# A fifth probability buffer, and values three units behind the scores, in an attention and mixture-of-experts layer

## The chip, the cores and the metric

One Trainium2 chip; the kernel runs on one of its cores. The metric is the device time of one execution in microseconds, the median of several runs. The engines are TensorE (PE; PEld is its weight load), VectorE (DVE), ScalarE (ACT), GpSimd (POOL) and SyncE (SP, which issues the DMAs). Each engine works through its own list of instructions in order; semaphores tie the lists together.

## What is computed

Input x has 2 batches of 2048 tokens with 512 features, in bf16. Cut to what matters:

```python
h = layernorm(x) * (1 + ca) + sa
x = x + ga * attention(h)          # 16 heads of 32 features, 4 groups of keys and values, causal
h = layernorm(x) * (1 + cb) + sb
x = x + gb * soft_moe(h)           # 16 experts, 128 slots each
# attention of one head:
p = softmax(where(causal, q @ k.T * scale, min))   # in f32
out = p @ v
```

The six modulation vectors come from a small product with a condition vector. Softmax subtracts each row's maximum; the kernel finds these maxima beforehand, from products of its own.

## The kernel before, in words

After a set-up, a loop runs over the two batches, and in each over four phases: layer norm and turning of x; projections and attention; residual, second layer norm and turning; experts and output. All engines meet at the end of a phase (`end_phase`, line 363).

**Units.** In attention the work of one head is cut into 20 units (`score_units`, line 59): for each of four blocks of 512 queries (j = 0 to 3) the key tiles up to the diagonal, two tiles of 128 keys a unit. A unit has 1024 columns, or 896 and 384 on the diagonal. A batch has UT = 320 units. Each unit passes four stations:

- TensorE, `scores(u)` (line 1575): the products of keys and queries, into one of two pairs of PSUM banks.
- ScalarE, `exp(u)` (line 826): the exponential, into slot u % 4 of `p32`, in f32. The upper 16 bits of each f32 value, read with a stride of two, are the high part `p_hi` (line 269).
- POOL (line 674) or VectorE (line 1187): the low half `p_lo = p32 - p_hi`, in fp16, into slot u % 4 of `p_lo`. `ON_POOL` (line 76) deals the units out by hand: up to head 13 POOL has seven of ten, VectorE units 2, 5 and 8 of ten; in the last two heads POOL has two of five, units 1 and 3.
- TensorE, `values(u)` (line 1594): 16 or fewer pairs of matmuls of `p_hi` and of `p_lo` with the values, summed in PSUM bank 4 over the units of one block.

**Order.** TensorE's step u (`attend`, line 1616) is: `scores(u + 2)`, which waits until `exp(u)` has freed the banks; two products for the row maxima of a head two further on (`score_rows`, line 1542; three banks in a ring, freed by VectorE's `take_maximum`, line 1160); `values(u - LAG)` with LAG = 2; and at some steps a transposition of maxima (`maxima_row`) or of finished outputs (`turn_quarter`). `exp(u)` waits for `scores(u)` and, for its slot, for `values(u - 4)`: `pv_done` starts at 4 (line 1503). VectorE's step u is its low half, if it has that unit, and then the two maxima (40 a head, none in the last two heads).

**Ends of a block and of a head.** When the last unit of a block has gone through `values`, ScalarE copies the sums out (`evacuate`, line 810), ahead of `exp(u)` of the unit that lies 2 + LAG behind (line 820). After a head's last block VectorE takes the reciprocal of the sums (`sums_inverse`, line 1173, 4 + LAG behind), and POOL adds and scales (`normalise`, line 653, two operations, 5 + LAG behind), each ahead of its low half at that place. In heads 4, 8 and 12 VectorE also splits the outputs of the finished group (`split_outputs`, line 1199, at steps 9 and 10), TensorE turns them (steps 11, 13, 15 and 17), and ScalarE copies them out.

**Residual.** During attention SP loads x again, 2 MB in one DMA, into `x_st` (line 480). In the next phase POOL waits for it once (line 685) and then adds tile after tile (`residual`, line 688): tiles 0 to 7 first, then tiles 8 to 15 between other work. SP issues the first expert loads at the start of that phase (line 516) and then the stores of x1.

**Memory.** `x_t` (line 249), the turned x, is read last by the projections, which end before `attend` begins. The place of `x_st` (line 310) in the next phase's plan overlaps `x_t`.

Of the kernel before, what the change touches and what calls it, by code (L numbers as in the profile page):

```python
# [14 lines left out]
F32 = mybir.dt.float32  # L15
BF16 = mybir.dt.bfloat16
FP16 = mybir.dt.float16
ALU = mybir.AluOpType
ACT = mybir.ActivationFunctionType
AX = mybir.AxisListType  # L20

P = 128
B, T, D = 2, 2048, 512
# [4 lines left out]
NT = T // P  # L28
# [3 lines left out]
E, S, HID = 16, 128, 128  # L32
NP = NT // 2
NCH = T // 512
LAG = 2
QC = T // 4
BANK = 512
ROPE_BASE = 1000000.0
# [2 lines left out]
SM_SCALE = DH ** -0.5  # L41
# [3 lines left out]
VW = 2 * DH + 1  # L45
# [23 lines left out]
NU = len(UNITS)  # L69
LAST = [max(k for k, u in enumerate(UNITS) if u[0] == j) for j in range(4)]  # L70
# [4 lines left out]
UT = H * NU  # L75
# [84 lines left out]
HT = NT // 2  # L160


def program(nc, x, wq, bq, wk, bk, wv, bv, wo, gamma, beta, mu, scale, w1, b1, w2, b2, cond, wmod, cos_tab, sin_tab, out):
# [5 lines left out]
    with keep:  # L169
# [3 lines left out]
        def sem(name):  # L173
            return keep.enter_context(nc.semaphore(name))

        ps = keep.enter_context(nc.psum_tensor("ps", [P, 8, BANK], F32))
# [68 lines left out]
        p32 = sb("p32", [P, 4, 2 * BANK], F32, ctx)  # L245
        p_lo = sb("p_lo", [P, 4, 2 * BANK], FP16, ctx)
        w_h = sb("w_h", [P, KT, NCOL + NROT], FP16, ctx)
        w_l = sb("w_l", [P, KT, NCOL + NROT], FP16, ctx)
        x_t = sb("x_t", [P, KT, T], BF16, ctx)
# [4 lines left out]
        v_stack = sb("v_stack", [P, HKV, NT, VW], FP16, ctx)  # L254
# [11 lines left out]
        o_sums = (o_sb[:, :, :], w_l[:, :, :].rearrange("p k n -> p (k n)").bitcast(F32)[:, 0:T].rearrange("p (t n) -> p t n", t=NT))  # L266
        o_h, o_l = (w_h[:, 2 * part:2 * part + 2, :].rearrange("p k n -> p (k n)")[:, 0:T].rearrange("p (t n) -> p t n", t=NT) for part in range(2))

        p_hi = p32[:, :, :].bitcast(BF16)[:, :, 1:4 * BANK:2]
        ctx.close()  # L270


# [37 lines left out]
        x_st = xn_tl[:, :, :].rearrange("p k t -> p (k t)").bitcast(BF16).rearrange("p (t d) -> p t d", t=NT)  # L310
# [4 lines left out]

        ld_c, ld_small, ld_wmod, ld_mu, ld_x, ld_w, ld_xr, ld_parts, st_parts = (
            sem(n) for n in ("ld_c", "ld_small", "ld_wmod", "ld_mu", "ld_x", "ld_w", "ld_xr", "ld_parts", "st_parts"))
        ld_b2, b2_clear, b2_split = sem("ld_b2"), sem("b2_clear"), sem("b2_split")  # L320
        ld_tab, ld_k = sem("ld_tab"), sem("ld_k")
        ld_q = [sem(f"ld_q_{r}") for r in range(2)]
# [19 lines left out]
        s_ps, exp_done, lo_dve, lo_pool, pv_done = (sem(n) for n in ("s_ps", "exp_done", "lo_dve", "lo_pool", "pv_done"))  # L342
# [16 lines left out]
        def settle(eng):  # L359

            eng.sem_inc(settled, 1)

        def end_phase(eng, b, k):

            eng.drain().then_inc(phase_done, 1)
            eng.wait_ge(phase_done, b * (5 * N_PHASES) + 5 * (k + 1))
            settle(eng)
# [8 lines left out]
        def scores_of(k, w):  # L376

            return ps[:, 2 * (k % 2):2 * (k % 2) + 2, :].rearrange("p a n -> p (a n)")[:, 0:w]
# [25 lines left out]
        def _(sp):  # L404
            def load(dst, src, signal, **form):
                sp.dma_start(dst, src, **form).then_inc(signal, 16)
# [28 lines left out]
            with sp.Fori(0, B) as b:  # L435
# [41 lines left out]
                    if n == N_FIRST + NF // PER_CHUNK - 1:  # L477
                        maxima_stored(0)
                stack_chunk(*before)
                load(x_st, x[b].rearrange("(t p) d -> p t d", p=P), ld_xr)  # L480
                for g in range(HKV):
                    for h in range(G):
                        if g * G + h + AHEAD - 1 < H:
                            maxima_stored(g * G + h + AHEAD - 1)
                        if g + 2 < HKV:
# [5 lines left out]
                            sp.wait_ge(ld_q[g % 2], b * (6 * NCH * 16) + 3 * NCH * 16 + (h + 1) * 48)  # L491
                            settle(sp)
                end_phase(sp, b, 1)

                def fetch_mu(e):

# [59 lines left out]
                for c in range(NG):  # L556
                    for e in range(E):
                        u = b * (NG * E) + c * E + e
# [22 lines left out]
        def _(pool):  # L581
# [30 lines left out]
            for m in range(4 * KT):  # L612
                q, k = m // KT, m % KT
# [12 lines left out]
            with pool.Fori(0, B) as b:  # L626
# [38 lines left out]
                def attend():  # L665
                    for u in range(UT):
                        for n, j in ended(u - 5 - LAG):
                            if j == 3:
                                normalise(n)
                        if ON_POOL[u]:  # L670

                            w = width(UNITS[u % NU][1])
                            pool.wait_ge(exp_done, b * UT + u + 3)
                            pool.tensor_tensor(p_lo[:, u % 4, 0:w], p32[:, u % 4, 0:w], p_hi[:, u % 4, 0:w],  # L674
                                               ALU.subtract).then_inc(lo_pool, 1)
                    normalise(H - 1)

# [4 lines left out]
                    low_halves(n)  # L682
                attend()
                end_phase(pool, b, 1)
                pool.wait_ge(ld_xr, (b + 1) * 16)
                settle(pool)

                def residual(t):

                    pool.wait_ge(y_done, b * NT + t + 1)  # L690
                    pool.tensor_tensor(xf[:, t, :], y_st[:, t % 4, :], x_st[:, t, :], ALU.add).then_inc(x1_done, 1)

# [48 lines left out]
        def _(act):  # L741
# [8 lines left out]
            for m in range(4 * KT):  # L750

                q, k = m // KT, m % KT
# [15 lines left out]
            with act.Fori(0, B) as b:  # L768
# [40 lines left out]

                def evacuate(n, j):  # L810

                    act.wait_ge(pv_done, b * UT + n * NU + LAST[j] + 5)
                    if j == 0:
                        act.wait_ge(o_done, b * H + n + 1)
                    act.activation(o_un[n % 2][:, 4 * j:4 * j + 4, :], ps[:, 4, 0:4 * VW].rearrange("p (t n) -> p t n", t=4),
                                   ACT.Copy).then_inc(o_evac, 1)

                def attend():
                    for u in range(UT):
                        for n, j in ended(u - 2 - LAG):  # L820
                            evacuate(n, j)
                        w = width(UNITS[u % NU][1])
                        act.wait_ge(s_ps, b * UT + u + 1)

                        act.wait_ge(pv_done, b * UT + u + 1)
                        act.activation(p32[:, u % 4, 0:w], scores_of(u, w), ACT.Exp, scale=SM_SCALE).then_inc(exp_done, 1)  # L826
                        for kind, i in (ITEMS_AT[u - 1] if u else []):
                            if kind == "row":
                                maxima_row(i, RING_BANK[kind, i])
                            elif kind == "turn":  # L830
                                outputs_quarter(i // 4, i % 4, RING_BANK[kind, i])
                    evacuate(H - 1, 3)
# [123 lines left out]
                for t in range(E):  # L956
                    n, r = b * NT + t, t % 2
# [41 lines left out]
        def _(dve):  # L999
# [100 lines left out]
            with dve.Fori(0, B) as b:  # L1100
# [76 lines left out]
                def attend():  # L1177
                    for u in range(UT):
                        for n, j in ended(u - 4 - LAG):
                            if j == 3:  # L1180
                                sums_inverse(n)
                        n, k = divmod(u, NU)
                        if not ON_POOL[u]:

                            w = width(UNITS[k][1])
                            dve.wait_ge(exp_done, b * UT + u + 3)
                            dve.tensor_tensor(p_lo[:, u % 4, 0:w], p32[:, u % 4, 0:w], p_hi[:, u % 4, 0:w],  # L1187
                                              ALU.subtract).then_inc(lo_dve, 1)
                        for kind, i in ITEMS_AT[u]:
                            if kind == "unit":  # L1190
                                take_maximum(i)
                        if n and n % G == 0 and k in SPLIT_STEPS:
                            split_outputs(n // G - 1, SPLIT_STEPS.index(k))
                        if k == NU - 1 and n + AHEAD < H:
                            dve.wait_ge(a_max, b * NM + (n + 1) * NA)
                            maxima_row(n + AHEAD)
                    sums_inverse(H - 1)
# [18 lines left out]
                for h in range(AHEAD):  # L1216
                    for m, (i, p) in enumerate(FIRST_UNITS):
                        u = h * NF + m
# [176 lines left out]
                for t in range(E):  # L1395
                    n, r = b * NT + t, t % 2
# [62 lines left out]
        def _(pe):  # L1459
# [4 lines left out]
            for j in range(2):  # L1464
                for kd in range(KT):
                    at = (j * KT + kd) * B
                    for k in range(KT):
                        mm = pe.matmul(ps[:, 0, at:at + B], wmod_sb[:, k, j * D + kd * P:j * D + (kd + 1) * P], c_s[:, k, :],
                                       start=(k == 0), stop=(k == KT - 1))
# [30 lines left out]
                                   start=False, stop=True)  # L1500
            mm.then_inc(bias_ps, 1)

            pe.sem_inc(pv_done, 4)
            late_r, last_r = pe.alloc_register("late"), pe.alloc_register("last")
            with pe.Fori(0, B) as b:
                with pe.Fori(0, NT // 2) as i:
# [87 lines left out]
                def values(u):  # L1594
                    n, k = divmod(u, NU)
                    g = n // G
                    j, tiles = UNITS[k]
                    if k == 0 or UNITS[k - 1][0] != j:

                        pe.wait_ge(o_evac, (b * H + n) * 4 + j + 1)  # L1600
                    if ON_POOL[u]:
                        pe.wait_ge(lo_pool, pool_units(b, u) + 1)
                    else:
                        pe.wait_ge(lo_dve, dve_units(b, u) + 1)
                    at = 0
                    for kt, q0 in tiles:
                        for qt in range(q0 // P, 4):

                            for part in (p_hi, p_lo):
                                mm = pe.matmul(ps[:, 4, qt * VW:(qt + 1) * VW], part[:, u % 4, at:at + P], v_stack[:, g, kt, :],  # L1610
                                               start=(kt == 0 and qt == 0 and part is p_hi),
                                               stop=(kt == 4 * j + 3 and part is p_lo), skip_group_check=True)
                            at += P
                    mm.then_inc(pv_done, 1)

# [232 lines left out]
```

## Time and profile before

| | us |
|---|---|
| median of 3 runs | 2962.86 |
| lowest, highest | 2961.27, 2963.13 |
| the profiled execution, its own time | 2963.2 |
| span of that execution, first to last instruction | 2961.4 |
| mean granted TensorE clock in it | 0.917 |

Busy shares of the span: PE 84%, PEld 48%, DVE 63%, ACT 43%, POOL 46%. The profile is of one execution. Times in its rows count from the start of the span. A busy share is an average over phases with different limits, so the rows below take attention by heads, and one head by engine. "[0.42 <-ACT p L826]" behind a row means that the engine was idle for 0.42 us just before it, and what ended that. In a timeline, "x5" merges five instructions of the same line that follow each other, named by the form of the first.

### The profile page before, as it was taken

How to read it: one execution, taken by the hardware profiler on the slowest of the kernel's cores; microseconds unless marked ns; L12 is line 12 of the kernel's file. 1: busy time of each engine (PE TensorE's matmuls, PEld its weight loads, DVE VectorE, ACT ScalarE, POOL GpSimd, SP SyncE). 2: the span in 40 equal slices, each digit the busy share in tenths (PEclk: the TensorE clock that was granted, in tenths of full speed). 3: DMA queues.
4: the chain of work that ended last, by engine and by line, in shares of the span. 5: the costliest groups of instructions: out<-in, count | busy, mean ns of one | idle time of the engine just before them, and what ended most of it. 6: DMA issues, size and time to landing. Idle time of an engine off the chain costs nothing.

```text
span 2961.4 us, 57985 instructions
## 1 busy us (share of the span) xinstructions
PE 2479.0 (84%) x20992; PEld 1420.2 (48%) x21016; DVE 1854.1 (63%) x2787; ACT 1278.8 (43%) x1834; POOL 1355.3 (46%) x896
## 2 busy tenths in 40 slices
PE   5688888888717999999956888888874499999998
PEld 3544555555403555554423455555551255555544
DVE  2658999998684333334535899999977633333363
ACT  1223665566435444442213165665562534444321
POOL 0246888887651000005633488878875200000375
PEclk9599999999857999999977999999997599999999
DMA  4322000000101222223442200000001012221343
GB/s 168 124 84 87 13 13 13 7 2 2 43 26 47 72 75 75 75 74 95 153 136 72 83 22 13 18 7 2 2 2 68 25 68 75 75 75 68 97 138 112
DMA packets 110845, 178.32 MB, mean 60 GB/s; under 512 B 15813, under 2 KB 61894, under 8 KB 108774
## 3 DMA queue, kind: packets, MB, share of 16 engines
q1 hardware_dynamic: 110278, 170.38, 17.5%
q8 instruction: 178, 2.92, 0.4%
q10 hardware_dynamic: 288, 4.19, 0.3%
q14 instruction: 101, 0.83, 0.1%
HBM read 109.39 MB, written 65.01 MB: 59 GB/s over the span
## 4 chain that ended last, share of the span: by engine, by line
PE 48%; POOL 25%; issue 16%; DVE 7%; ACT 2%; DMA 1%; DVEq 1%; POOLq 0%; SPq 0%; ACTq 0%
POOL p_lo L674 20%; PE ps L1704 12%; PE ps L1727 11%; PE ps L1768 4%; PE ps L1771 4%; PE ps L1769 4%; PE ps L1717 2%; PE ps L1537 2%; PE ps L1677 1%; PE ps L1475 1%; POOL xf L697 1%; PE ps L1745 1%; PE ps L1546 1%; DVE row_max L1165 1%; POOL cos L659 1%
## 5 line engine op out<-in xcount | busy, mean ns | idle before, releaser
L674 POOL TENSOR_TENSOR p_lo<-p 128x1024 f16<-128x1024 f32 (+2 forms) x424 | 777.1, 1855 | 172.9 <-ACT p L826 171.5
L826 ACT ACTIVATE p<-ps 128x1024 f32<-128x1024 f32 (+2 forms) x640 | 569.5, 895 | 334.6 <-PE ps L1610 331.4
L1165 DVE TENSOR_REDUCE row_max<-ps 128x1 f32<-128x512 f32 (+2 forms) x1120 | 609.8, 599 | 76.6 <-PE ps L1549 44.4
L734 POOL TENSOR_TENSOR o_th<-o_th,token_max 128x512 f32<-128x512 f32 x128 | 189.8, 1508 | 931.3 <-ACT token_max L971 838.1
L1546 PE MATMUL ps<-k_stack,q_stack 96*128 96x512 f16 (+3 forms) x1280 | 392.1, 358 | 88.7 <-DVE row_max L1165 68.1
L1610 PE MATMUL ps<-v_stack,p 128*128 128x65 f16 x4352 | 365.5, 197 | 48.1 <-POOL p_lo L674 46.9
L1588 PE MATMUL ps<-q_stack,k_stack 97*128 97x512 f16 (+3 forms) x1280 | 373.2, 362 | 35.6 <-ACT p L826 30.3
L1610 PEld LDWEIGHTS ps<-v_stack,p 128*128 128x128 bf16 x4352 | 316.5, 100 | 105.8 <-POOL p_lo L674 65.0
L1610 PE MATMUL ps<-v_stack,p_lo 128*128 128x65 f16 x4352 | 364.1, 197 | 0.0
L1704 PE MATMUL ps<-xn_th,mu_ring 128*128 128x512 f16 x1024 | 327.4, 388 | 11.7 <-ACT o_th L921 7.6
L1187 DVE TENSOR_TENSOR p_lo<-p 128x1024 f16<-128x1024 f32 (+1 forms) x216 | 313.7, 1457 | 29.5 <-ACT p L826 29.5
L1355 DVE TENSOR_REDUCE half_max<-l_st 128x1 f32<-128x1024 f32 x64 | 78.1, 1220 | 398.0 <-ACT l_st L916 398.0
L1727 PE MATMUL ps<-xln_h,o_tl 128*128 128x512 f16 x1024 | 320.2, 379 | 0.0
L1610 PEld LDWEIGHTS ps<-v_stack,p_lo 128*128 128x128 f16 x4352 | 302.9, 100 | 21.5 <-issue 3.9
L1546 PEld LDWEIGHTS ps<-k_stack,q_stack 96*128 96x128 f16 x1280 | 121.5, 99 | 268.6 <-DVE row_max L1165 152.2
L1425 DVE TENSOR_TENSOR o_tl<-o_th 128x512 f16<-128x512 f32 x128 | 160.6, 1267 | 93.6 <-ACT o_th L951 84.0
L1704 PE MATMUL ps<-xn_tl,mu_ring 128*128 128x512 f16 x512 | 198.1, 387 | 0.0
L1727 PE MATMUL ps<-xln_l,o_tl 128*128 128x512 f16 x512 | 194.0, 379 | 0.0
L1769 PE MATMUL ps<-so_l,o_th 128*128 128x512 f16 x512 | 194.0, 379 | 0.0
L1768 PE MATMUL ps<-so_h,o_th 128*128 128x512 f16 x512 | 193.7, 378 | 0.0
L1771 PE MATMUL ps<-so_h,o_tl 128*128 128x512 f16 x512 | 192.9, 377 | 0.0
L951 ACT ACTIVATE o_th<-o_th 128x512 f32<-128x512 f32 x128 | 79.0, 628 | 231.1 <-POOL o_th L734 231.1
(237 smaller groups left out, 4066.5 us busy)
## 6 DMA issues: line engine op xcount, KB each, us to landing
logits_scratch<-l_st SPq DMA_DIRECT2D x64, 512.0 KB, 4.2
o_th<-logits_scratch SPq DMA_DIRECT2D x128, 256.0 KB, 3.0
w_sb<-in_L_ffn_W_dram SPq DMA_DIRECT2D x64, 256.0 KB, 2.8
q_stack<-qk_scratch SPq DMA_DIRECT2D x96, 128.0 KB, 2.9
qk_scratch<-o_tl SPq DMA_DIRECT2D x40, 256.0 KB, 2.2
mu_ring<-mu_scratch SPq DMA_DIRECT2D x32, 256.0 KB, 5.0
x_scratch<-xf SPq DMA_DIRECT2D x32, 256.0 KB, 2.0
xn_th<-x_scratch SPq DMA_DIRECT2D x8, 1024.0 KB, 8.2
```

The lines of the kernel that those rows point to most:

```text
L674: pool.tensor_tensor(p_lo[:, u % 4, 0:w], p32[:, u % 4, 0:w], p_hi[:, u % 4, 0:w], ALU.subtract).then_inc(lo_pool, 1)
L826: act.activation(p32[:, u % 4, 0:w], scores_of(u, w), ACT.Exp, scale=SM_SCALE).then_inc(exp_done, 1)
L1165: dve.reduce_max(row_max[:, (w // NA + AHEAD) % 2, i, p:p + 1], ps[:, RING_BANK["unit", w], 0:cols], AX.X).then_inc(a_max, 1)
L1187: dve.tensor_tensor(p_lo[:, u % 4, 0:w], p32[:, u % 4, 0:w], p_hi[:, u % 4, 0:w], ALU.subtract).then_inc(lo_dve, 1)
L1546: mm = pe.matmul(ps[:, bank, 0:w], q_stack[0:SROWS, g % 2, h, i * P:(i + 1) * P], k_stack[0:SROWS, g, p * BANK:p * BANK + w], start=True, ...
L1588: mm = pe.matmul(ps[:, bank, col:col + QC - q0], k_stack[:, g, kt * P:(kt + 1) * P], q_stack[:, g % 2, h, j * QC + q0:(j + 1) * QC], start ...
L1610: mm = pe.matmul(ps[:, 4, qt * VW:(qt + 1) * VW], part[:, u % 4, at:at + P], v_stack[:, g, kt, :], start=(kt == 0 and qt == 0 and part is ...
L1704: mm = pe.matmul(ps[:, q, :], mu_ring[:, t % 3, left, k, :], right[:, k, q * BANK:(q + 1) * BANK], start=(m == 0), stop=(m == 3 * KT - 1))
L1727: mm = pe.matmul(ps[:, 6, :], num_t[:, r, left, a, :], (xln_h, xln_l)[right][:, a, :], start=(a == 0 and left == right), stop=(a == NT - 1 ...
L1768: pe.matmul(ps[:, t % NB, :], c_hi[:, r, at], so_h[:, e, :], start=(e == 0), stop=False)
L1769: pe.matmul(ps[:, t % NB, :], c_hi[:, r, at], so_l[:, e, :], start=False, stop=False)
L1771: pe.matmul(ps[:, t % NB, :], c_lo[:, r, at], so_h[:, e, :], start=False, stop=(e == E - 1))
```

## The change

The values follow the scores by three units instead of two, and a fifth slot for `p32` and `p_lo` is laid into the part of `x_t` that no longer has a reader in attention. That part overlaps the second half of `x_st`, so x is loaded again in two halves: the first where the whole was, the second after attention has ended, and POOL waits for each half ahead of its first tile. All places that are counted from LAG move by one unit.

```diff
-LAG = 2
+LAG = 3
+UR = 5
...
-        p_hi = p32[:, :, :].bitcast(BF16)[:, :, 1:4 * BANK:2]
+        spare = x_t[:, :, :].rearrange("p k t -> p (k t)")[:, 5 * 2 * BANK:8 * 2 * BANK]
+        p32_r = [p32[:, r] for r in range(4)] + [spare[:, 0:4 * BANK].bitcast(F32)]
+        p_lo_r = [p_lo[:, r] for r in range(4)] + [spare[:, 4 * BANK:6 * BANK].bitcast(FP16)]
+        p_hi_r = [p.bitcast(BF16)[:, 1:4 * BANK:2] for p in p32_r]
...
+        ld_xr = [sem(f"ld_xr_{r}") for r in range(2)]
...
-                load(x_st, x[b].rearrange("(t p) d -> p t d", p=P), ld_xr)
+                load(x_st[:, 0:HT], x[b, 0:HT * P].rearrange("(t p) d -> p t d", p=P), ld_xr[0])
...
                 end_phase(sp, b, 1)
+                load(x_st[:, HT:NT], x[b, HT * P:T].rearrange("(t p) d -> p t d", p=P), ld_xr[1])
...
-                            pool.tensor_tensor(p_lo[:, u % 4, 0:w], p32[:, u % 4, 0:w], p_hi[:, u % 4, 0:w],
+                            pool.tensor_tensor(p_lo_r[u % UR][:, 0:w], p32_r[u % UR][:, 0:w], p_hi_r[u % UR][:, 0:w],
...
-                pool.wait_ge(ld_xr, (b + 1) * 16)
-                settle(pool)
...
                 def residual(t):
+                    if t % HT == 0:
+                        pool.wait_ge(ld_xr[t // HT], (b + 1) * 16)
+                        settle(pool)
...
-                    act.wait_ge(pv_done, b * UT + n * NU + LAST[j] + 5)
+                    act.wait_ge(pv_done, b * UT + n * NU + LAST[j] + UR + 1)
...
-                        act.activation(p32[:, u % 4, 0:w], scores_of(u, w), ACT.Exp, scale=SM_SCALE).then_inc(exp_done, 1)
+                        act.activation(p32_r[u % UR][:, 0:w], scores_of(u, w), ACT.Exp, scale=SM_SCALE).then_inc(exp_done, 1)
...
-                            dve.tensor_tensor(p_lo[:, u % 4, 0:w], p32[:, u % 4, 0:w], p_hi[:, u % 4, 0:w],
+                            dve.tensor_tensor(p_lo_r[u % UR][:, 0:w], p32_r[u % UR][:, 0:w], p_hi_r[u % UR][:, 0:w],
...
-            pe.sem_inc(pv_done, 4)
+            pe.sem_inc(pv_done, UR)
...
-                            for part in (p_hi, p_lo):
-                                mm = pe.matmul(ps[:, 4, qt * VW:(qt + 1) * VW], part[:, u % 4, at:at + P], v_stack[:, g, kt, :],
+                            for part in (p_hi_r[u % UR], p_lo_r[u % UR]):
+                                mm = pe.matmul(ps[:, 4, qt * VW:(qt + 1) * VW], part[:, at:at + P], v_stack[:, g, kt, :],
```

## Rows read from the trace of the kernel before

**Rows 1.** The page's first line.

```profile
span 2961.4 us, 57985 instructions
```

**Rows 2.** Busy time by stretch: heads 3, 4, 5, 14, then attention of batch 0.

```profile
core 0: us, PE busy (x) PEld busy (x) DVE busy (x) ACT busy (x) POOL busy (x), PEclk, DMA share, GB/s
363.32:394.47 31.15, 27.26 (x386) 17.76 (x385) 29.48 (x49) 19.01 (x25) 27.82 (x16) 1.00 0.05 15
394.47:433.00 38.53, 32.26 (x418) 21.06 (x417) 35.21 (x51) 22.57 (x30) 28.95 (x16) 0.91 0.05 12
433.00:465.57 32.57, 28.86 (x386) 18.80 (x385) 29.30 (x49) 19.01 (x25) 27.64 (x16) 0.95 0.05 14
731.92:760.00 28.08, 21.43 (x342) 15.26 (x343) 19.10 (x15) 19.35 (x28) 19.01 (x10) 0.94 0.01 2
269.00:788.00 519.00, 443.39 (x6123) 291.30 (x6122) 466.78 (x701) 311.56 (x408) 428.39 (x242) 0.95 0.04 12
```

**Rows 3.** Waits in head 3: engine, for whom, us in total, times, longest.

```profile
PE ps L1546 <- DVE row_max L1165: 2.1, 4, 0.5
...
PE ps L1610 <- POOL p_lo L674: 1.2, 2, 0.8
DVE row_max L1165 <- PE ps L1549: 1.2, 2, 1.0
```

**Rows 4.** Timeline of POOL, head 3 and the start of head 4.

```profile
364.84 3.53 POOL L674 TENSOR_TENSOR p_lo<-p 128x1024 f16<-128x1024 f32 x2 [2.44 <-ACT p L826]
...
371.02 9.00 POOL L674 TENSOR_TENSOR p_lo<-p 128x1024 f16<-128x1024 f32 x5
380.44 4.26 POOL L674 TENSOR_TENSOR p_lo<-p 128x1024 f16<-128x1024 f32 x2 [0.42 <-ACT p L826]
385.04 8.51 POOL L674 TENSOR_TENSOR p_lo<-p 128x1024 f16<-128x1024 f32 x5 [0.33 <-ACT p L826]
395.98 3.53 POOL L674 TENSOR_TENSOR p_lo<-p 128x1024 f16<-128x1024 f32 x2 [2.44 <-ACT p L826]
```

**Rows 5.** Two of POOL's low halves of head 3, each by itself.

```profile
372.88 2.87 POOL L674 TENSOR_TENSOR p_lo<-p 128x1024 f16<-128x1024 f32 x1
...
375.71 1.89 POOL L674 TENSOR_TENSOR p_lo<-p 128x1024 f16<-128x1024 f32 x1
```

**Rows 6.** Timeline of VectorE in head 3: four low halves and one wait.

```profile
363.70 1.22 DVE L1187 TENSOR_TENSOR p_lo<-p 128x1024 f16<-128x1024 f32 x1
...
371.89 2.10 DVE L1187 TENSOR_TENSOR p_lo<-p 128x1024 f16<-128x1024 f32 x1
...
377.16 1.16 DVE L1165 TENSOR_REDUCE row_max<-ps 128x1 f32<-128x384 f32 x2 [1.04 <-PE ps L1549]
...
379.72 1.38 DVE L1187 TENSOR_TENSOR p_lo<-p 128x1024 f16<-128x1024 f32 x1
...
384.21 1.57 DVE L1187 TENSOR_TENSOR p_lo<-p 128x1024 f16<-128x1024 f32 x1
```

**Rows 7.** Turning head 4: a wait of TensorE, and a stretch of 5 us behind it.

```profile
414.17 0.39 PE L1546 MATMUL ps<-k_stack,q_stack 96*128 96x512 f16 x1 [2.00 <-DVE row_max L1165]
...
418.00:423.00 5.00, 5.00 (x56) 3.38 (x55) 3.38 (x6) 3.21 (x4) 1.47 (x1) 0.63 0.02 5
```

**Rows 8.** Head 14: POOL's normalisation, low halves behind it, and TensorE's stop.

```profile
736.56 1.48 POOL L659 TENSOR_TENSOR sin<-sin 128x512 f32<-128x512 f32 x1 [1.19 <-DVE o_rec L1175]
...
740.00 4.73 POOL L674 TENSOR_TENSOR p_lo<-p 128x1024 f16<-128x1024 f32 x2
...
742.93 0.24 PE L1610 MATMUL ps<-v_stack,p 128*128 128x65 f16 x1 [3.53 <-POOL p_lo L674]
```

**Rows 9.** Loading x again: the DMA; POOL's first and ninth residual.

```profile
xn_tl<-in_L_attn_x_dram SPq DMA_DIRECT2D x1, 2048.0 KB, 8.2
...
797.86 1.15 POOL L691 TENSOR_TENSOR xf<-xn_th,xn_tl 128x512 f32<-128x512 f32 x1 [9.64 <-DVE xn_th L1239]
...
818.73 1.61 POOL L691 TENSOR_TENSOR xf<-xn_th,xn_tl 128x512 f32<-128x512 f32 x1
```

More of the change, by code:

```diff
@@ L314, in program @@
         ctx.close()
-        ld_c, ld_small, ld_wmod, ld_mu, ld_x, ld_w, ld_xr, ld_parts, st_parts = (
-            sem(n) for n in ("ld_c", "ld_small", "ld_wmod", "ld_mu", "ld_x", "ld_w", "ld_xr", "ld_parts", "st_parts"))
+        ld_c, ld_small, ld_wmod, ld_mu, ld_x, ld_w, ld_parts, st_parts = (
+            sem(n) for n in ("ld_c", "ld_small", "ld_wmod", "ld_mu", "ld_x", "ld_w", "ld_parts", "st_parts"))
+        ld_xr = [sem(f"ld_xr_{r}") for r in range(2)]
         ld_b2, b2_clear, b2_split = sem("ld_b2"), sem("b2_clear"), sem("b2_split")
@@ L1607, in values @@
                         for qt in range(q0 // P, 4):
-                            for part in (p_hi, p_lo):
-                                mm = pe.matmul(ps[:, 4, qt * VW:(qt + 1) * VW], part[:, u % 4, at:at + P], v_stack[:, g, kt, :],
-                                               start=(kt == 0 and qt == 0 and part is p_hi),
-                                               stop=(kt == 4 * j + 3 and part is p_lo), skip_group_check=True)
+                            for part in (p_hi_r[u % UR], p_lo_r[u % UR]):
+                                mm = pe.matmul(ps[:, 4, qt * VW:(qt + 1) * VW], part[:, at:at + P], v_stack[:, g, kt, :],
+                                               start=(kt == 0 and qt == 0 and part is p_hi_r[u % UR]),
+                                               stop=(kt == 4 * j + 3 and part is p_lo_r[u % UR]), skip_group_check=True)
                             at += P
```

## The prediction

> **What bounds the kernel now.** I read the page's head for the span, then the windows by head, then the waits of one head, then the timelines of POOL and VectorE in it. One execution has a span of 2961.4 us [rows 1]; its own time was 2963.2 us, and the median of the runs shown is 2962.86 us, 0.3 us less. The change works in attention, 519 us of each of the two batches [rows 2]. A batch has 16 heads of 20 units. Six of them (2, 3, 6, 7, 10, 11) look like head 3, at 31.1 to 31.4 us. Heads 1, 5 and 9 look like head 5, at 32.6 us; there TensorE's mean granted clock is 0.95, not 1.00. Heads 4, 8 and 12 carry the splitting and turning of a finished group and look like head 4, at 38.5 us (head 12: 40.0). Heads 0 and 13 take 30.4 and 30.5 us. The last two have no maxima left and look like head 14, at 28.1 us [rows 2].
>
> In head 3, VectorE works 29.48 of 31.15 us and POOL 27.82, so two engines are near their limits. TensorE is stopped by POOL's low halves twice, 1.2 us together; the same moment shows on VectorE as waits for TensorE's row scores, 1.2 us in two pieces, the longer 1.04 us [rows 2, 3, 6]. That is what a later `values` could remove. The second thing to see is that POOL and VectorE do not subtract at the same time. VectorE's low half at 371.89 lasts 2.10 us to 373.99, while one beside idle POOL (363.70) lasts 1.22. POOL's next low half begins at 372.88, and lasts 2.87 instead of 1.89 us [rows 5, 6]. The excess on VectorE, 0.88 us, is about the rest of POOL's earlier operation; the excess on POOL, 0.98 us, is the work of VectorE's. So each of the two operations holds the other off.
>
> From this comes the reading that decides. In head 3, POOL is occupied from 364.84 to 393.55 (385.04 + 8.51), 28.71 us, with idle pieces of 0.42 and 0.33 us only; in each of those two VectorE is doing a low half of its own (379.72 to 381.10 and 384.21 to 385.78). Then POOL is idle 2.44 us until ScalarE has unit 3 of the next head, as at 395.98 [rows 4, 6]. So from unit 3 to unit 1 of the next head there is practically no moment at which neither engine subtracts. A later `values` takes no work from this chain.
>
> The Trainium skill, "SBUF — State Buffer", section "Who interferes with whom", says that a VectorE instruction with two SBUF inputs and a GpSimd instruction that reads SBUF exclude each other, and that the second to issue waits for the first to end. The trace agrees: 2.10 against 1.22 us and 2.87 against 1.89 us [rows 5, 6]. By it, more slack between the engines frees none of these instructions; without it one would credit the change with the whole 1.2 us of each head.
>
> **The change part by part.** *Values one unit later, five buffers.* No instruction is added or taken away in a unit. ScalarE's `exp(u)` waits for `values(u-5)` instead of `values(u-4)`; both stand in TensorE's step u-2, so that wait stays where it is. What changes is that `values(u)` may find its low half one step later. The two stops of TensorE in a head, 1.2 us, fall away or shrink. In heads like head 3, and in heads 0, 1, 5, 9 and 13, I set the gain at nothing, since the chain above stays and takes the time back; what hides it is POOL's and VectorE's 28.71 us. Bounds: a gain of 1.4 us a head (VectorE's waits for TensorE, 1.2 and 0.2 us), and a loss of 1.4 us (32.57 - 31.15, what the half clock costs head 5 [rows 2]), taken up in the third rival.
>
> *Turning heads.* In head 4 POOL works 28.95 of 38.53 us, so 9.6 us are idle and the chain has gaps [rows 2]. Up to the split the order is that of head 3, so the same two stops of 1.2 us come ahead of it; I take 1.2 us a head as gained. Bounds: nothing, since TensorE later waits 2.00 us for VectorE and is then granted a mean clock of 0.63 between 418 and 423 us, most of it the level of 1.2 GHz [rows 7], which the change does not touch; and 2.6 us, if the split also gets in front of one more of POOL's operations (1.2 + 1.4, one unit). Three heads: 3.6 us.
>
> *Last two heads.* TensorE stands 3.53 us until 742.93 for POOL's low half of unit 6. POOL normalises the previous head before it: two operations from 736.56, after 1.19 us of waiting for VectorE's reciprocal, and only then, at 740.00, two low halves in 4.73 us [rows 8]. With the new distance the normalisation comes behind unit 6, in front of unit 8. POOL's sum to the end of unit 8 is the same, so unit 8 is now the late one; but it is due a unit later. One unit of such a head is 28.08 / 20 = 1.4 us, and that is what I take for each. Bounds: nothing, and 3.5 us, the whole stop. Two heads: 2.8 us.
>
> *Normalisation, reciprocal and evacuation one unit later.* `evacuate`, `sums_inverse` and `normalise` keep their order to each other. Behind the moved `normalise` POOL queues the low half of unit 7 instead of 6, and that has the extra unit. `normalise` takes 2.65 us (368.37 to 371.02 [rows 4]). In the turning heads the split at step 9 now comes two units behind it instead of three; that cover is used up only if VectorE reaches the split within about 2.7 us of the normalisation's start. I put both at nothing, between -0.3 and +1 us a head.
>
> *Second half of x.* One DMA becomes two of 1 MB each, and the second is issued when the phase has ended, ahead of the expert loads and the stores of x1. The whole 2 MB took 8.2 us to land, so 8.2 us is the upper bound for half. The first residual runs at 797.86; the first that needs the second half is POOL's ninth, at 818.73 [rows 9]. The cover is some 20 us, so nothing; without it, up to 8 us. Three more DMAs are queued behind this one on SP, none needed within 20 us; the stores of x1 start up to about 5 us later and have the same cover. The extra issue and its semaphore: nothing, at most 1 us a batch.
>
> **Sum.** 3.6 + 2.8 = 6.4 us a batch, 12.8 us for two: 2963.2 - 12.8 = 2950.4 against the profiled execution, so 2950 against the median.
>
> **The rivals.** *The stops were the bound (large gain).* If VectorE's waits set the pace in all eleven other heads, they give 11 x 1.4 = 15.4 us a batch, and heads 1, 5 and 9 lose their half clock, 3 x 1.4 = 4.2. With 6.4 that is 26 us, twice 52: 2911. For it: VectorE is 95% busy and its only waits are those. Against it: the chain of rows 4 without gaps. The skill's "Perfetto Trace Analysis", section "Optimization Strategy", says that a gap which repeats on the engine that should be full can mean too few buffers; that is this rival.
>
> *Slower: half clock in ordinary heads.* Now TensorE's longest wait for VectorE in head 3 is 0.5 us [rows 3]. If TensorE runs ahead by the 1.2 us that POOL cost it, and VectorE is held by POOL all the same, those waits gather into single ones behind VectorE's low halves of units 12 and 15; in the turning head a single one of 2.00 us is followed by half clock [rows 7]. The price is 1.4 us a head (head 5 against head 3). Eight more heads in each batch would pay 2 x 8 x 1.4 = 22.4 us, less the 12.8: 2973. It ends slower than before from about ten such heads on (12.8 / 1.4), slower by over 6 us from about fourteen. The skill's "TensorE: Matmul & The Clock Gate", section "A second HAM failure mode: psum-queue depth-cycling", says that frequent short idles between groups of matmuls are enough to make the clock swing; head 5, which has the same stops as head 3 and yet a mean clock of 0.95, agrees.
>
> *Nothing changes.* The late low half moves from unit 6 or 7 to unit 8 at its full length, or TensorE waits as long for VectorE: 2960, within 5 us of now. Likewise if the added distance does nothing because `exp` still waits for the same step of TensorE.
>
> **How the numbers follow.** The forecast of this size has 0.43, the large gain 0.20, nothing 0.16, slower by half clock 0.21. About 0.2%, 6 us, is what a measurement of this kernel can tell from no change. The forecast's own range is 2938 to 2958, its two parts between nothing and nearly twice their size; a tenth of it lies within 6 us of now. So faster: 0.38 + 0.20 = 0.58; the same: 0.16 + 0.05 + 0.01 = 0.22; slower: 0.20. The range goes from 2914, just inside the large gain, to 2974, which holds the priced slower case; beyond each end I leave a tenth.
>
> **What would show it.** Right: heads like head 3 still take 31 us, with VectorE's low halves longer than now and its waits for TensorE shorter; turning heads 37 us; the stop of 3.53 us in head 14 down to about 2 and placed at unit 8; POOL's ninth residual without a wait for the DMA. Wrong towards the large gain: ordinary heads at 30 us. Wrong towards slower: a mean clock below 1.00 in heads that have 1.00 now, with single TensorE waits of about 2 us for VectorE. The prediction as a whole is wrong if the time outside attention moves by more than 2 us.

## The result and the profile after

The changed kernel takes 2942.42 us (median of 5 runs, 2938.17 to 2947.78); the kernel before takes 2962.86. The ratio is 0.9932, with an interval of 0.9918 to 0.9947, so it is faster by 20 us. The forecast was 2950, in a range of 2914 to 2974. The profiled execution took 2943.74 us:

```profile
span 2941.9 us, 57993 instructions
```

That is 19.5 us less span than in [rows 1]. Windows of the changed kernel: heads 3, 4, 5, 12 and 14 of batch 0, the attention of batch 0 cut as in [rows 2], 5 us of the turning head, and the start of the output projection behind attention:

```profile
core 0: us, PE busy (x) PEld busy (x) DVE busy (x) ACT busy (x) POOL busy (x), PEclk, DMA share, GB/s
363.11:394.53 31.42, 27.14 (x386) 17.88 (x385) 29.70 (x49) 19.04 (x26) 28.32 (x16) 1.00 0.05 15
394.53:431.36 36.83, 32.55 (x418) 21.41 (x417) 32.61 (x51) 22.55 (x29) 29.96 (x16) 0.91 0.05 13
431.36:462.78 31.42, 27.20 (x386) 17.83 (x385) 29.62 (x49) 19.05 (x25) 28.23 (x16) 1.00 0.05 15
656.35:692.68 36.33, 30.81 (x418) 20.84 (x417) 32.69 (x51) 22.53 (x29) 29.64 (x16) 0.95 0.01 2
723.32:751.00 27.68, 22.10 (x341) 15.32 (x342) 21.39 (x15) 19.86 (x27) 20.61 (x11) 0.94 0.01 1
269.00:779.00 510.00, 434.16 (x6127) 287.71 (x6125) 465.27 (x703) 312.20 (x408) 437.13 (x242) 0.98 0.04 10
415.00:420.00 5.00, 4.83 (x38) 2.96 (x37) 2.53 (x6) 3.23 (x5) 3.91 (x3) 0.57 0.02 5
785.00:787.00 2.00, 2.00 (x5) 0.71 (x5) 0.00 (x0) 0.86 (x1) 0.00 (x0) 0.50 0.33 99
```

Read against [rows 2], each kind of head went its own way. The heads like head 3 grew from 31.15 to 31.42 us. Head 5 went from 32.57 to 31.42, and its mean granted clock from 0.95 to 1.00. Head 4 went from 38.53 to 36.83, and VectorE's work in it from 35.21 to 32.61 us. From head to head, batch 0 adds up as follows:

| heads | before, us each | after, us each | sum, us |
|---|---|---|---|
| turning: 4, 8, 12 | 38.53, 38.51, 39.96 | 36.83, 36.26, 36.33 | -7.6 |
| 1, 5, 9 | 32.57 to 32.59 | 31.42 to 31.47 | -3.4 |
| 2, 3, 6, 7, 10, 11 | 31.14 to 31.38 | 31.41 to 31.47 | +1.6 |
| 0 and 13 | 30.36, 30.48 | 30.11, 30.64 | -0.1 |
| 14 and 15, to the start of the output projection | 63.35 together | 61.63 together | -1.7 |

Together that is 11.2 us. Attention began 0.9 us later, and the output projection now starts at the level of 1.2 GHz (0.50 in the last window) and gives back 1.5 us (12.22 against 10.74 us for the first 49 of its matmuls in the trace). So the first residual comes 8.8 us earlier, at 789.02 instead of 797.86 [rows 9]. The other 10.7 us come behind it, where batch 1 does much the same: its attention, from head 0 to the output projection, takes 514.6 instead of 525.8 us.

Inside head 3, the waits of the changed kernel (engine, for whom, us in total, times, longest) and VectorE's low halves of units 8, 12 and 15 with one wait:

```profile
PEld ps L1553 <- DVE row_max L1172: 6.2, 8, 1.7
PE ps L1553 <- DVE row_max L1172: 3.4, 4, 1.4
...
DVE row_max L1172 <- PE ps L1553: 1.2, 2, 0.8
...
PE ps L1617 <- POOL p_lo L680: 0.4, 1, 0.4
```

```profile
371.52 1.21 DVE L1194 TENSOR_TENSOR p_lo<-p 128x1024 f16<-128x1024 f32 x1
...
376.91 1.29 DVE L1172 TENSOR_REDUCE row_max<-ps 128x1 f32<-128x512 f32 x2 [0.79 <-PE ps L1553]
378.12 1.96 DVE L1194 TENSOR_TENSOR p_lo<-p 128x1024 f16<-128x1024 f32 x1
...
383.35 2.20 DVE L1194 TENSOR_TENSOR p_lo<-p 128x1024 f16<-128x1024 f32 x1
```

TensorE's stops for POOL went from 1.2 to 0.4 us, as later values should make them. Its stops for VectorE went from 2.1 to 3.4 us, the longest from 0.5 to 1.4 [rows 3]. VectorE's unit 8 became 0.89 us shorter, and its units 12 and 15 became 0.58 and 0.63 us longer [rows 6]. That is 0.32 us more in these three. VectorE's whole work in the head grew by 0.22 us (29.48 to 29.70), POOL's by 0.50 (27.82 to 28.32), and the head is 0.27 us longer. The chain of operations that hold each other off was not shortened; its delays fell on other units.

### The profile page after: what moved, and what is told of

The parts are those of the page before. It is cut to its first block, busy times and chain, and to the rows that moved or that the text cites. A ratio compares the mean times of both kernels' runs of the same rounds, so it can differ in the third digit from the quotient of the medians.

```text
span 2941.9 us, 57993 instructions
## 1 busy us (share of the span) xinstructions
PE 2461.5 (84%) x20992; PEld 1413.2 (48%) x21016; DVE 1846.6 (63%) x2787; ACT 1280.3 (44%) x1834; POOL 1372.5 (47%) x896
## 4 chain that ended last, share of the span: by engine, by line
PE 50%; POOL 21%; issue 15%; DVE 8%; ACT 2%; DMA 1%; DVEq 1%; POOLq 0%; SPq 0%; ACTq 0%
POOL p_lo L680 12%; PE ps L1711 12%; PE ps L1734 11%; POOL x_t L680 5%; PE ps L1775 4%; PE ps L1778 4%; PE ps L1776 4%; PE ps L1724 2%; DVE row_max L1172 2%; PE ps L1544 2%; PE ps L1553 2%; PE ps L1684 1%; PE ps L1482 1%; POOL xf L704 1%; PE ps L1617 1%
## 5 line engine op out<-in xcount | busy, mean ns | idle before, releaser
L680 POOL TENSOR_TENSOR p_lo<-p 128x1024 f16<-128x1024 f32 (+2 forms) x312 | 579.6, 1871 | 129.9 <-ACT p L833 128.5
L833 ACT ACTIVATE p<-ps 128x1024 f32<-128x1024 f32 (+2 forms) x512 | 460.4, 902 | 281.2 <-PE ps L1617 278.3
L1553 PE MATMUL ps<-k_stack,q_stack 96*128 96x512 f16 (+3 forms) x1280 | 380.5, 354 | 111.9 <-DVE row_max L1172 91.8
L1617 PE MATMUL ps<-v_stack,p 128*128 128x65 f16 x3520 | 286.7, 195 | 24.2 <-POOL p_lo L680 23.5
L1194 DVE TENSOR_TENSOR p_lo<-p 128x1024 f16<-128x1024 f32 (+1 forms) x200 | 281.6, 1410 | 8.5 <-ACT p L833 8.4
L1617 PE MATMUL ps<-v_stack,p_lo 128*128 128x65 f16 x3520 | 285.9, 194 | 0.0
L1617 PEld LDWEIGHTS ps<-v_stack,p 128*128 128x128 bf16 x3520 | 248.7, 99 | 69.9 <-POOL p_lo L680 34.2
L1617 PEld LDWEIGHTS ps<-v_stack,p_lo 128*128 128x128 f16 x3520 | 237.1, 98 | 14.4 <-issue 1.7
L680 POOL TENSOR_TENSOR x_t<-x_t 128x896 f16<-128x896 f32 (+1 forms) x112 | 201.9, 1803 | 8.9 <-ACT x_t L833 8.9
```

The lines of the kernel that those rows point to most:

```text
L680: pool.tensor_tensor(p_lo_r[u % UR][:, 0:w], p32_r[u % UR][:, 0:w], p_hi_r[u % UR][:, 0:w], ALU.subtract).then_inc(lo_pool, 1)
L833: act.activation(p32_r[u % UR][:, 0:w], scores_of(u, w), ACT.Exp, scale=SM_SCALE).then_inc(exp_done, 1)
L1194: dve.tensor_tensor(p_lo_r[u % UR][:, 0:w], p32_r[u % UR][:, 0:w], p_hi_r[u % UR][:, 0:w], ALU.subtract).then_inc(lo_dve, 1)
L1553: mm = pe.matmul(ps[:, bank, 0:w], q_stack[0:SROWS, g % 2, h, i * P:(i + 1) * P], k_stack[0:SROWS, g, p * BANK:p * BANK + w], start=True, ...
L1617: mm = pe.matmul(ps[:, 4, qt * VW:(qt + 1) * VW], part[:, at:at + P], v_stack[:, g, kt, :], start=(kt == 0 and qt == 0 and part is p_hi_r[ ...
```

## The experiments

Timed beside these runs, the kernel before took 2962.1 to 2962.9 us. Ratios are to that.

**The fifth slot alone** (the changed kernel):

```diff
-LAG = 3
+LAG = 2
```

> The changed kernel with the values two units behind again: five slots, nothing else. Theory (what pays is that a low half is due one step later, and the slot is only the room for that): the exponential of a unit now waits for a step of TensorE that is one earlier, but VectorE and POOL set the pace, so ordinary heads stay at 31.0 to 31.4 us, TensorE's two stops for POOL (1.2 us a head) stay, and the time is 2955 to 2964. Rival (the slots were what ScalarE lacked): ScalarE's 10.8 us of waiting a head shrinks, and the time is 2943 or less.

It took 3009.92 us, ratio 1.0154 (1.0138 to 1.0170): 47 us slower, which no theory had. One head like head 3 in its windows, whole and two pieces of it, and its timeline of TensorE's stops:

```profile
335.35:369.44 34.09, 29.85 (x386) 19.30 (x385) 30.17 (x49) 18.61 (x25) 27.97 (x16) 0.90 0.05 14
345.00:350.00 5.00, 3.73 (x43) 2.37 (x44) 3.15 (x5) 1.10 (x3) 5.00 (x3) 0.72 0.00 0
350.00:355.00 5.00, 5.00 (x49) 3.15 (x48) 3.36 (x5) 2.19 (x3) 3.58 (x3) 0.60 0.01 3
```

```profile
345.00 0.20 PE L1617 MATMUL ps<-v_stack,p 128*128 128x65 f16 x1 [0.88 <-POOL p_lo L680]
...
346.68 0.39 PE L1553 MATMUL ps<-k_stack,q_stack 96*128 96x512 f16 x1 [0.51 <-DVE row_max L1172]
...
347.83 0.23 PE L1617 MATMUL ps<-v_stack,p 128*128 128x65 f16 x1 [0.76 <-POOL p_lo L680]
```

TensorE still stops for POOL: a free slot lets ScalarE run ahead, but `values` waits for the low half in the same step as before. Three stops of 0.88, 0.51 and 0.76 us come within 4 us, and during the third the granted clock falls to 0.50, the level of 1.2 GHz; the two pieces have 0.72 and 0.60. Every ordinary head has a mean clock of 0.90 and takes some 3 us more. It is the price of the third rival at twice the size, and without the single wait of 2 us that the rival asked for. The Trainium skill, "TensorE: Matmul & The Clock Gate", section "A second HAM failure mode: psum-queue depth-cycling", says that frequent short idles between groups of matmuls make the clock swing; this trace agrees, with 0.60 behind those three stops. Such stops do not settle it, though: in the kernel before, 0.48, 0.51 and 0.76 us at the same place left head 3 at 1.00 and were followed by 0.50 in head 5.

**The later values alone** (the kernel before):

```diff
-LAG = 2
+LAG = 3
```

> The kernel before with the values three units behind and four slots. Theory: the exponential of a unit then waits for the step of TensorE that is right in front of it, so exponential (1.0 us) and step (about 1.8 us) follow each other unit by unit: some 2.5 us a unit instead of 1.6, 50 us a head, about 3500 us in all. Rival (the distance alone pays and needs no slot): 2940 to 2950.

It took 4084.65 us, ratio 1.3794 (1.3772 to 1.3816). The mechanism is the expected one, `exp` waiting a step longer for its slot; the size is beyond it, since the clock fell too: ordinary heads take 72 us at 0.50, where 50 were expected. A stretch of its attention:

```profile
500.00:600.00 100.00, 70.77 (x594) 43.16 (x592) 46.44 (x72) 31.05 (x39) 37.37 (x23) 0.57 0.02 5
```

So neither half of the change works by itself: the slot alone costs 47 us, the distance alone 1122, and both together gain 20.

**Normalisation and reciprocal one unit later, in the kernel before:**

```diff
-                        for n, j in ended(u - 5 - LAG):
+                        for n, j in ended(u - 6 - LAG):
...
-                        for n, j in ended(u - 4 - LAG):
+                        for n, j in ended(u - 5 - LAG):
```

> The kernel before with VectorE's reciprocal and POOL's normalisation one unit later, values and slots as before. Theory: unit 7 or 8 is late instead of unit 6, and is due as early as ever; ordinary heads stay at 31.1 us within 0.4, head 14 at 28 us, the time is 2955 to 2966. Rival (the gain came from the moved normalisation, not from the distance of the values): 2942 to 2950, with turning heads at 36.5 us.

2971.23 us, ratio 1.0030 (1.0018 to 1.0043): a little slower than either forecast, with head 3 at 32.27 us, its clock at 0.95, and head 4 at 39.7 us. Moved by itself, it gains nothing.

**x in two halves, in the kernel before:**

```diff
-                load(x_st, x[b].rearrange("(t p) d -> p t d", p=P), ld_xr)
+                load(x_st[:, 0:HT], x[b, 0:HT * P].rearrange("(t p) d -> p t d", p=P), ld_xr[0])
...
+                load(x_st[:, HT:NT], x[b, HT * P:T].rearrange("(t p) d -> p t d", p=P), ld_xr[1])
```

> The kernel before with x loaded again in two halves, the second after attention. Theory: POOL's first use of the second half comes 20 us later, so nothing: 2961 to 2965. Rival (the load delays the stores of x1 or the residual): up to 8 us a batch slower, 2970 to 2979.

2962.55 us, ratio 0.9997 (0.9987 to 1.0007): nothing, as forecast.

**The changed kernel with the ends of a block where they were** (evacuation, reciprocal and normalisation one unit earlier again):

```diff
-                        for n, j in ended(u - 5 - LAG):
+                        for n, j in ended(u - 4 - LAG):
...
-                        for n, j in ended(u - 2 - LAG):
+                        for n, j in ended(u - 1 - LAG):
...
-                        for n, j in ended(u - 4 - LAG):
+                        for n, j in ended(u - 3 - LAG):
```

> The changed kernel with evacuation, reciprocal and normalisation back at the units where they were: the distance of the values and the fifth slot alone. Theory (the distance pays; where the normalisation stands matters little once a low half is due a unit later): 2936 to 2950, ordinary heads 31.2 to 31.6 us without half clock, turning heads 36 to 37. Rival (distance and moved normalisation are both needed): 2955 to 2970, with half clock back in some ordinary heads.

3012.53 us, ratio 1.0163 (1.0149 to 1.0177); theory and rival both missed. Waits of its head 3, which takes 32.71 us at a clock of 1.00:

```profile
ACT sin L822 <- PE ps L1617: 5.1, 3, 2.2
...
PE ps L1595 <- ACT p L833: 3.6, 3, 1.4
```

ScalarE reaches the evacuation (L822) a unit early and waits there for `values` of the block's last unit. The exponentials behind it come late, and TensorE's scores wait for their banks. The edit had two parts, so the next one takes the evacuation out of it.

**The changed kernel with normalisation and reciprocal alone where they were** (as above, without the middle pair of lines):

> The changed kernel with VectorE's reciprocal and POOL's normalisation back at the units where they were; the evacuation stays where the change puts it. Theory (the loss with all three moved back was ScalarE's wait in the evacuation, 5.9 us a head, since the last values of a block come a step later; the normalisation's place matters little): 2936 to 2952, ordinary heads 31.2 to 31.6 us. Rival (the normalisation must move along with the values): 2955 to 2975.

2956.23 us, ratio 0.9976 (0.9967 to 0.9985): the rival's range, not the theory's. Its ordinary heads take 31.20 to 31.47 us and none is left at 32.6, so heads 1, 5 and 9 owe their gain to the later values with their slot. Its turning heads take 40.35, 39.01 and 39.06 us, so theirs is gone: without the moved normalisation they are together 1.4 us longer than in the kernel before. Head 4 of this run: the window, then the timeline of VectorE around the split and of POOL ahead of it, then the same stretch of the changed kernel (L1213 and L1216 are the two large operations of the split, L668 the second one of the normalisation):

```profile
394.27:434.62 40.35, 33.32 (x418) 22.18 (x417) 34.94 (x51) 22.74 (x30) 29.03 (x16) 0.87 0.04 11
```

```profile
402.65 2.11 DVE L1194 TENSOR_TENSOR p_lo<-p 128x1024 f16<-128x1024 f32 x1
...
406.82 2.64 DVE L1213 CAST w_h<-o_sb 128x2048 f16<-128x2048 f32 x1
...
410.44 2.70 DVE L1216 TENSOR_TENSOR w_h<-o_sb,w_h 128x2048 f16<-128x2048 f32 x1
...
414.26 2.50 DVE L1194 TENSOR_TENSOR p_lo<-p 128x1024 f16<-128x1024 f32 x1
...
401.79 4.73 POOL L680 TENSOR_TENSOR p_lo<-p 128x1024 f16<-128x1024 f32 x2
```

```profile
402.94 1.21 DVE L1194 TENSOR_TENSOR p_lo<-p 128x1024 f16<-128x1024 f32 x1
...
406.20 1.80 DVE L1213 CAST w_h<-o_sb 128x2048 f16<-128x2048 f32 x1
...
408.99 2.91 DVE L1216 TENSOR_TENSOR w_h<-o_sb,w_h 128x2048 f16<-128x2048 f32 x1
...
413.02 1.50 DVE L1194 TENSOR_TENSOR p_lo<-p 128x1024 f16<-128x1024 f32 x1
...
403.02 2.05 POOL L668 TENSOR_TENSOR o_sb<-sin,o_rec 128x512 f32<-128x512 f32 x1
```

With the normalisation in its new place VectorE's four operations take 2.5 us less (7.42 against 9.95 us), about the difference in VectorE's whole work in head 4 (32.61 against 34.94). In the run above VectorE reaches its low half at 402.65, behind a low half of POOL, and takes 2.11 us. In the changed kernel it gets there at 402.94, just ahead of POOL's L668, and takes 1.21; now L668 takes 2.05 us instead of 1.06. So where POOL stands when VectorE reaches its operation decides who waits, and the normalisation, two POOL operations in a row, moves POOL against VectorE. Part of the 3.5 us between the two heads goes with the clock: 0.87 against 0.91, with four stops of TensorE for VectorE of 1.27 to 2.00 us instead of a single large one, which in the changed kernel is

```profile
412.56 1.20 PE L1553 MATMUL ps<-k_stack,q_stack 96*128 96x512 f16 x2 [2.22 <-DVE row_max L1172]
```

**Does exclusion set the ordinary heads?** First the kernel before, then the changed one, with VectorE's subtraction replaced by a copy of the high part, which has one input:

```diff
-                            dve.tensor_tensor(p_lo[:, u % 4, 0:w], p32[:, u % 4, 0:w], p_hi[:, u % 4, 0:w],
-                                              ALU.subtract).then_inc(lo_dve, 1)
+                            dve.tensor_copy(p_lo[:, u % 4, 0:w], p_hi[:, u % 4, 0:w]).then_inc(lo_dve, 1)
```

> The kernel before, where VectorE's low halves are copies of the high part: one input instead of two, the subtraction of these units left out. Theory (VectorE's and POOL's subtractions exclude each other, and that chain sets ordinary heads): VectorE's copies are all near 1.2 us, POOL's low halves all near 1.89, ordinary heads fall from 31.15 to 27.5 to 29.5 us, the time to 2890 to 2925. Rival (the exclusion is there but something else, such as the sum of VectorE's work or TensorE's steps, sets the heads): ordinary heads stay within 0.7 us, 2945 to 2962.

> The changed kernel with the same edit: VectorE's low halves are copies of the high part, the subtraction of these units left out. Theory: without the exclusion the later values have no chain to give their time back to, so ordinary heads become as fast as or faster than those of the kernel before with that edit, by up to 1.2 us, and the time is 2870 to 2910. Rival: no fall of ordinary heads, 2925 to 2942.

They took 2886.36 us (0.9743, 0.9728 to 0.9757) and 2879.99 us (0.9719, 0.9704 to 0.9733), with ordinary heads of 28.90 and 29.05 us. The heads fall as the theory has it, but with the later values they are 0.15 us longer. As proof this is mixed, as the groups of instructions in head 3 of the first show (busy us, mean ns):

```profile
L674 POOL TENSOR_TENSOR p_lo<-p 128x1024 f16<-128x1024 f32 x8 | 15.5, 1960 | 2.7 <-ACT p L826 2.7
...
L1187 DVE CAST p_lo<-p 128x1024 f16<-128x1024 bf16 x4 | 4.1, 1014 | 0.0
```

The copy is shorter than the subtraction (0.68 us undisturbed against 1.22), and with a mean of 1.01 it was still held off. So the head lost work as well as exclusion. The next pair puts a row maximum over the same 1024 columns there, which takes as long as the subtraction:

```diff
-                            dve.tensor_tensor(p_lo[:, u % 4, 0:w], p32[:, u % 4, 0:w], p_hi[:, u % 4, 0:w],
-                                              ALU.subtract).then_inc(lo_dve, 1)
+                            if u < NU:
+                                dve.tensor_tensor(p_lo[:, u % 4, 0:w], p32[:, u % 4, 0:w], p_hi[:, u % 4, 0:w], ALU.subtract).then_inc(lo_dve, 1)
+                            else:
+                                dve.reduce_max(p_lo[:, u % 4, 0:1], p32[:, u % 4, 0:w], AX.X).then_inc(lo_dve, 1)
```

> The kernel before, where from head 1 on VectorE's low halves are replaced by a row maximum over the same columns: one input, one column of output, about as long as the undisturbed subtraction (1.22 us); the subtraction of these units is left out. Theory (the exclusion of VectorE's and POOL's subtractions, not VectorE's own work, sets ordinary heads): VectorE's instructions are 1.1 to 1.3 us each, POOL's low halves 1.89, ordinary heads 28.3 to 29.5 us, the time 2890 to 2920. Rival (VectorE's own work sets them): the instruction is as long as before when undisturbed, so ordinary heads stay above 30.3 us, 2940 or more.

> The changed kernel with the same edit. Theory: with the exclusion gone, the later values also take away VectorE's waits of 1.2 us a head for TensorE, so ordinary heads are 27.6 to 28.8 us and shorter than those of the run before with that edit, the time 2865 to 2900. Rival: the later values are worth nothing in ordinary heads even then, 28.5 us or more and not shorter than there.

They took 2872.07 us (0.9695, 0.9681 to 0.9710) and 2874.53 us (0.9704, 0.9689 to 0.9718). Head 3 of the kernel before, by groups, unchanged and then with the row maximum:

```profile
L674 POOL TENSOR_TENSOR p_lo<-p 128x1024 f16<-128x1024 f32 x8 | 17.1, 2154 | 3.2 <-ACT p L826 3.2
...
L1187 DVE TENSOR_TENSOR p_lo<-p 128x1024 f16<-128x1024 f32 x4 | 6.3, 1566 | 0.0
```

```profile
L674 POOL TENSOR_TENSOR p_lo<-p 128x1024 f16<-128x1024 f32 x8 | 15.0, 1892 | 3.2 <-ACT p L826 3.2
...
L1190 DVE TENSOR_REDUCE p_lo<-p 128x1 f16<-128x1024 f32 x4 | 4.8, 1211 | 0.0
```

Now POOL's mean is its undisturbed 1.89 us and VectorE's 1.21, and the head takes 28.97 instead of 31.15 us: exclusion costs an ordinary head 2.2 us. The time fell further than forecast (2890 to 2920). The same pair also answers what the change is worth without exclusion. Ordinary heads are 28.63 against 28.97 us, so the later values then gain 0.3 us each, not the 1.2 us of VectorE's waits; head 4 takes 37.03 against 35.51 us, at a granted clock of 0.91 against 1.00, and in total the two kernels are level. So the change's 20 us come only together with the exclusion. Why the clock falls in the turning heads there stays open. The Trainium skill, "SBUF — State Buffer", section "Who interferes with whom", says that on trn2 a reduction never contends with GpSimd, while a copy can; POOL's 1892 against 1960 ns agrees.

**The split's two steps apart**, in the changed kernel and in the one before:

```diff
-SPLIT_STEPS = [9, 10]
+SPLIT_STEPS = [9, 13]
```

> The changed kernel with the two parts of the split at steps 9 and 13 instead of 9 and 10. Theory (a turning head costs more than the 5 us of its split because both parts together stop TensorE for 2.2 us, and half clock follows): no stop above 1.5 us in turning heads, mean clock there 1.00, 33 to 35 us each, the time 2925 to 2937. Rival (VectorE's added work alone makes these heads long): 36 to 37 us, the time within 4 us of 2942.

> The kernel before with the two parts of the split at steps 9 and 13. Theory (the stop behind the split is a matter of the split, and the later values only shorten it): turning heads fall from 38.5 to 35 to 36.5 us, the time is 2943 to 2955, still above the 2933 of the changed kernel with that edit. Rival (without the later values TensorE is stopped by POOL and falls to half clock there all the same): above 37.5 us, 2957 or more.

2933.06 us (0.9902, 0.9886 to 0.9917) and 2941.11 us (0.9929, 0.9915 to 0.9942). Head 4 of the first in its windows, its longest stop in TensorE's timeline, then heads 4 and 5 in the windows of the second:

```profile
392.97:427.74 34.77, 29.65 (x418) 19.58 (x417) 33.50 (x51) 22.52 (x30) 30.46 (x16) 1.00 0.05 13
```

```profile
419.10 0.72 PE L1553 MATMUL ps<-k_stack,q_stack 96*128 96x512 f16 x2 [1.04 <-DVE row_max L1172]
```

```profile
393.49:428.67 35.18, 29.56 (x418) 19.51 (x417) 34.13 (x51) 22.54 (x29) 29.85 (x16) 1.00 0.05 14
428.67:461.20 32.53, 28.82 (x386) 18.75 (x385) 29.31 (x49) 19.01 (x25) 27.64 (x16) 0.95 0.04 14
```

The stop of 2.00 us before [rows 7], 2.22 us in the changed kernel, shrinks to 1.04, and the half clock behind it is gone. One constant in the old kernel is worth as much as the whole change (2941.11 against 2942.42 us, a little more than its theory gave it), but it leaves head 5 at 0.95. On top of the change it gives 2933.06 us, the fastest kernel here that computes everything.

## Why the prediction was right in direction and small in size

**Ordinary heads at nothing: right.** They lost 0.27 us each, within the bounds of 1.4. That the chain of POOL and VectorE sets these heads is shown: without exclusion the same head falls to 28.97 us. That it hid a gain of 1.2 us or more is not: without it the later values gave 0.3 us. The rival of a large gain, at 30 us a head, did not come. One sign was missed: VectorE's waits for TensorE stayed at 1.2 us instead of shrinking. Another came in part: two of three low halves shown are longer, one is shorter.

**Turning heads: the term that was mis-sized.** They give 7.6 us a batch instead of 3.6: 1.7, 2.25 and 3.6 each. The step that failed is "I put both at nothing" of the moved reciprocal and normalisation, with bounds of -0.3 to +1 us. With them back in their old place the turning heads take 39 to 40 us, so the move is worth 2.7 to 3.5 us in each. By the same run the 1.2 us that the sum did credit to these heads, for the stops ahead of the split, was not there: the later values without the move made head 4 longer (40.35 against 38.53). That the sum came out near the measured time is in part luck, with 3.4 us a batch from heads 1, 5 and 9 that it did not have. The prediction looked at what waits for the normalisation, and nothing in head 4 is held up by it. It did not ask where POOL's operations then fall against VectorE's, although it had just named these as exclusive. The bound of 2.6 us (the split in front of one more of POOL's operations) names the right mechanism in the wrong part. The stop behind the split did stay, as forecast, at 2.22 us and with half clock after it.

**Heads 1, 5 and 9: forecast nothing, measured 1.1 us each.** The forecast gave them their lost clock back only under the large gain. But the later values cut the stops for POOL (1.2 to 0.4 us in heads 3 and 5) without speeding up the chain, and the clock of 1.00 came all the same; the run with the normalisation in its old place shows it too. Why the kernel before lost it in these heads and not in head 3, with the same stops, stays open.

**Last two heads: 1.7 instead of 2.8 us a batch.** The single stop went from 3.53 to 2.97 us, not to 2:

```profile
736.74 0.24 PE L1617 MATMUL ps<-v_stack,p 128*128 128x65 f16 x1 [2.97 <-POOL p_lo L680]
```

```profile
729.72 2.26 POOL L665 TENSOR_TENSOR sin<-sin 128x512 f32<-128x512 f32 x1
732.06 1.92 POOL L668 TENSOR_TENSOR w_l<-sin,o_rec 128x512 f32<-128x512 f32 x1
733.95 4.50 POOL L680 TENSOR_TENSOR p_lo<-p 128x1024 f16<-128x1024 f32 x2
```

POOL's timeline has the normalisation behind unit 6 and the late low half behind it, as predicted. But its two operations take 4.2 us there, against 3.4 before (736.56 to 740.00 [rows 8]) and 2.65 in head 3. The 0.8 us more is about what the stop of 2.97 us has too much; that this is the whole cause was not tried.

**Second half of x: nothing, as forecast.** It is issued at 784.66 and lands 6.1 us later. POOL's ninth residual, the first that needs it, waits as long for VectorE as the ones before it, and for nothing else:

```profile
802.72 1.16 POOL L698 TENSOR_TENSOR xf<-xn_th,xn_tl 128x512 f32<-128x512 f32 x1 [0.57 <-DVE xn_th L1246]
```

The row at 818.73 [rows 9] is the tenth, not the ninth; the ninth is at 811.56, so the cover was 13.7 us and not 20, which was still enough.

**Half clock in ordinary heads: not in the changed kernel**, all of whose heads like head 3 and head 5 have 1.00, although TensorE's stops for VectorE did gather to 1.4 us as that rival said. The slot alone shows that ordinary heads can lose the clock, but behind shorter stops, two of three of them for POOL.

**Outside attention: the prediction's own sign against itself came.** It called itself wrong as a whole if the time there moved by more than 2 us. From head 0 to the output projection the two batches are 11.2 and 11.3 us shorter, 22.5 together, but the span only 19.5, so the rest grew by 3.0 us. The output projections, begun at half clock, take 1.5 and 1.4 us more (27.57 to 29.05 and 27.58 to 28.94), a term that the sum did not have.

## What to carry to other kernels

Where two engines exclude each other, look at the work of both as one list: slack between them freed next to nothing here, but anything that shifts one against the other, even an operation that holds nobody up, changes who is held off. A deeper pipeline is buffer, distance and every place counted from the distance together; the buffer alone, the distance alone, and the evacuation left behind each made this kernel slower. Before adding a buffer, try to spread the burst: one constant gave as much here.

## What was unexpected of the hardware

- Short stops can go with a lost clock: with 0.88, 0.51 and 0.76 us within 4 us it fell to 0.50, while in head 3 of the changed kernel single stops of 1.1 and 1.4 us left it at 1.00. Nor are equal stops a sure sign: in the kernel before the same three kept it in head 3 and lost it in head 5.
- A copy with a single input was held off beside POOL's subtraction, 1.01 us on average against 0.68; a row maximum over the same columns, at 1.21, was not.
- A gain can be paid back by the next stage: the output projection now starts at a granted clock of 0.50 and takes 12.22 instead of 10.74 us.
